# Block 0's second norm: transposed by VectorE squares and ScalarE moves instead of TensorE

### Which function is being tuned?

```python
x = hidden_states                                  # (2, 2048, 512)
n = layernorm(x)
i = silu(n @ Wi) * sigmoid(-(n @ Wf))
a = sigmoid(n @ Wf)
o = scan(h[t] = a[t] * h[t-1] + i[t])              # along the sequence
o = o * rsqrt(mean(o * o) + eps) * g_norm_weight * silu(n @ Wg)
x = x + o @ Wo
n = layernorm(x)                                   # the second norm
w = top2(softmax(n @ gate_w.T)), renormalised, * 16
x = x + n @ W.T + sum over experts of w[e] * (n @ A[e].T) @ B[e].T
```

### Which lines change?

`transposed_by_pe` is now true of the last block alone. Block 0's second norm so goes through `norm2_apply` with a VectorE transpose for each tile and through `x2_moves`, `x2_hi` and `x2_lo` in step 1; the sixteen TensorE transposes of that step, with their `t2_hi` and `t2_lo`, are gone. The places of the moves in ScalarE's order of step 1 differ from those of the other steps, and one weight split of VectorE stands elsewhere. Counts of semaphores follow.

```diff
--- before.py
+++ after.py
@@ -148,11 +148,11 @@
         def transposed_by_pe(b):
 
 
-            return is_block(b, 0) or is_block(b, NBLK - 1)
+            return b is not None and b.j == NBLK - 1
 
         def bank_t2(b, n):
 
-            return tp[1] if n % 2 else tp[0] if is_block(b, 0) else bank[QG]
+            return tp[1] if n % 2 else bank[QG]
 
 
         T1_FIRST = [tp[1], tp[0], main[0], main[1]]
@@ -410,7 +410,9 @@
             def x2_moves(b, i, groups):
 
 
-                act.wait_ge(s_x2sq, NT * (b.j - 1) + (i + 1) * NT // 2)
+                act.wait_ge(s_x2sq, NT * b.j + (i + 1) * NT // 2)
+                if is_block(b, 0) and i == 1 and 0 in groups:
+                    act.wait_ge(s_wlo, DVE_ALL - 1)
                 for q in groups:
                     for r in range(NSQ):
                         src = xn[q * SQ:(q + 1) * SQ, i * NT // 2:(i + 1) * NT // 2, :].rearrange(
@@ -420,11 +422,11 @@
                         nc.scalar.activation(dst, src, ACT.Copy).then_inc(s_x2mv, 1)
 
             def x2_hi(b, i):
-                act.wait_ge(s_x2mv, MOVES * (b.j - 1) + (i + 1) * MOVES // 2)
+                act.wait_ge(s_x2mv, MOVES * b.j + (i + 1) * MOVES // 2)
                 nc.scalar.activation(half_of(x2T_h, i), moved[i], ACT.Copy).then_inc(s_t2hi, NT // 2)
 
             def t2_hi(b, n):
-                act.wait_ge(s_t2, n + 1 + (0 if is_block(b, 0) else NT))
+                act.wait_ge(s_t2, n + 1)
                 nc.scalar.activation(tile_of(x2T_h, n), by_chunk(bank_t2(b, n)), ACT.Copy).then_inc(s_t2hi, 1)
 
             def forget(b, c):
@@ -530,12 +532,14 @@
                     forget(now, c)
                     if prev is None and c == 1:
                         split_weights(G_FFN01)
-                    if moves and c == 0:
+                    if moves and c == 0 and prev.j > 0:
                         x2_moves(prev, c, (0, 1))
                     put(now, c)
+                    if is_block(prev, 0) and c == 0:
+                        x2_moves(prev, c, (0, 1))
                     if moves and c == 1:
                         x2_moves(prev, c, (0, 1))
-                    if moves and c == 0:
+                    if moves and c == 0 and prev.j > 0:
                         x2_moves(prev, c, (2, 3))
                     if prev is None and c == 0:
                         split_weights(G3)
@@ -553,9 +557,6 @@
                         hw_hi(prev)
                     if moves and c == 1:
                         x2_moves(prev, c, (2, 3))
-                    if is_block(prev, 0) and c == 1:
-                        t2_hi(prev, 2)
-                        t2_hi(prev, 3)
                     if c == 2 and prev is None:
                         norm1_squares(nxt)
                     elif c == 2 and nxt is not None:
@@ -564,8 +565,7 @@
                     if c == 0 and prev is None:
                         norm1_sums(prev, nxt)
                     if is_block(prev, 0) and c == 0:
-                        t2_hi(prev, 0)
-                        t2_hi(prev, 1)
+                        x2_moves(prev, c, (2, 3))
                     og_hi(now, c)
                     if moves and c < 2:
                         x2_hi(prev, c)
@@ -766,14 +766,12 @@
                 if n == 0:
                     if is_block(b, 0):
                         dve.wait_ge(s_wlo_pool, POOL_ALL)
-                    elif is_block(b, 1):
-                        dve.wait_ge(s_t2, NT)
                     else:
-                        dve.wait_ge(s_x2mv, MOVES * (b.j - 1))
+                        dve.wait_ge(s_x2mv, MOVES * b.j)
                     if not by_pe:
                         dve.wait_ge(s_sq, NK * b.j + NK)
                 elif not by_pe:
-                    dve.wait_ge(s_x2sq, NT * (b.j - 1) + n)
+                    dve.wait_ge(s_x2sq, NT * b.j + n)
                 dve.wait_ge(s_rstd2, NT * b.j + n + 1)
                 dst = xn[:, n, :] if by_pe else o[:, :]
                 nc.vector.tensor_scalar(dst, x1[:, n, :], mv2[:, n, 0:1], rstd2[:, n:n + 1],
@@ -829,15 +827,11 @@
                     scan(now, c)
                     if prev is not None and c == 3:
                         hw_lo(prev)
-                    if is_block(prev, 0) and c == 1:
-                        t2_lo(prev, 2)
-                        t2_lo(prev, 3)
                     if prev is None and c == 0:
                         split_weights(G3)
                     gated(now, c)
                     if is_block(prev, 0) and c == 0:
-                        t2_lo(prev, 0)
-                        t2_lo(prev, 1)
+                        split_weights(G_FFN2)
                     og_lo(now, c)
                     if prev is not None and not transposed_by_pe(prev) and c < 2:
                         x2_lo(prev, c)
@@ -847,8 +841,6 @@
                         split_wo()
                     if prev is None and c == 2:
                         split_weights(G_FFN3)
-                    if is_block(prev, 0) and c == 0:
-                        split_weights(G_FFN2)
                     if is_block(prev, 0) and c == 1:
                         split_weights(G_B)
                     if c == 2 and nxt is not None:
@@ -912,9 +904,7 @@
 
             def norm2_transposes(b, n):
 
-                if n == 0 and is_block(b, 0):
-                    pe.wait_ge(s_x1, NT)
-                elif n == 1:
+                if n == 1:
                     pe.wait_ge(s_ms, NSQ * (b.j + 1))
                 elif n > 1:
                     pe.wait_ge(s_t2lo, NT * b.j + n - 1)
@@ -1034,14 +1024,8 @@
                 projection(now, 0, QI)
                 projection(now, 0, QG)
                 projection(now, 1, QF)
-                if is_block(prev, 0):
-                    norm2_transposes(prev, 0)
-                    norm2_transposes(prev, 1)
                 projection(now, 1, QI)
                 projection(now, 1, QG)
-                if is_block(prev, 0):
-                    norm2_transposes(prev, 2)
-                    norm2_transposes(prev, 3)
                 for q in range(3):
                     projection(now, 2, q)
                 if prev is not None:
```

### What did one profiled run look like?

How to read it: one execution, slowest core, us unless ns; L and a number is a source line. 1 busy time by engine, 2 the same in 40 slices (tenths; PEclk the granted TensorE clock), 3 DMA queues, 4 the chain that set the end, 5 groups by cost and what they waited for, 6 DMA issues and landing times.

```text
span 524.6 us, 7248 instructions
## 1 busy us (share of the span) xinstructions
PE 515.6 (98%) x2598; PEld 440.6 (84%) x2598; DVE 416.8 (79%) x795; ACT 281.9 (54%) x620; POOL 56.0 (11%) x71
## 2 busy tenths in 40 slices
PE   7999899999999999999999999999999999999997
PEld 7878688898898888988889988889888888898887
DVE  7779997699668987789758997689966898678573
ACT  5686235521996149941699207973199623973020
POOL 3030210012000120002100020000300012000110
PEclk9999899999999999999999999999999999999999
DMA  7821040011301231012400114002140110000202
GB/s 260 324 99 43 0 161 0 33 69 46 135 2 41 81 121 40 1 42 81 161 0 1 61 62 160 1 1 102 26 156 1 41 73 8 1 1 2 80 1 80
DMA packets 15796, 34.07 MB, mean 65 GB/s; under 512 B 1680, under 2 KB 1680, under 8 KB 15632
## 3 DMA queue, kind: packets, MB, share of 16 engines
q1 hardware_dynamic: 15760, 33.61, 17.6%
HBM read 25.18 MB, written 8.42 MB: 64 GB/s over the span
## 4 chain that ended last, share of the span: by engine, by line
PE 88%; DVE 6%; DMA 3%; ACT 1%; issue 1%; SPq 0%; DVEq 0%; ACTq 0%
PE psum_m L899 10%; PE psum_m L900 10%; PE psum_m L901 10%; PE psum_f L899 5%; PE psum_f L901 5%; PE psum_f L900 5%; PE psum_i L900 5%; PE psum_i L901 5%; PE psum_i L899 5%; PE psum_g L900 5%; PE psum_g L899 5%; PE psum_g L901 5%; PE psum_t L899 3%; PE psum_t L901 3%; PE psum_t L900 3%; DMA x_seq<-in_x 2%
## 5 line engine op out<-in xcount | busy, mean ns | idle before, releaser
L899 PE MATMUL psum_m<-wffn_h,x2T_h 128*128 128x324 f32 x188 | 59.2, 315 | 0.0
L438 ACT ACTIVATE decay<-psum_f 128x512 f32<-128x512 f32 x32 | 18.6, 583 | 74.4 <-PE psum_f L901 73.9
L900 PE MATMUL psum_m<-wffn_l,x2T_h 128*128 128x324 f32 x188 | 58.3, 310 | 0.0
L901 PE MATMUL psum_m<-wffn_h,x2T_l 128*128 128x324 f32 x188 | 58.2, 310 | 0.0
L899 PE MATMUL psum_f<-xnT_h,wproj_h 128*128 128x512 f32 (+1 forms) x132 | 52.4, 397 | 2.3 <-DVE xnT_l L634 2.2
L901 PE MATMUL psum_f<-xnT_h,wproj_l 128*128 128x512 f32 (+1 forms) x132 | 51.7, 392 | 0.0
L900 PE MATMUL psum_f<-xnT_l,wproj_h 128*128 128x512 f32 (+1 forms) x132 | 51.7, 391 | 0.0
L899 PE MATMUL psum_g<-xnT_h,wproj_h 128*128 128x512 f32 x128 | 50.7, 396 | 0.3 <-DVE gate L667 0.3
L899 PE MATMUL psum_i<-xnT_h,wproj_h 128*128 128x512 f32 x128 | 50.6, 396 | 0.0
L900 PE MATMUL psum_i<-xnT_l,wproj_h 128*128 128x512 f32 x128 | 50.6, 395 | 0.0
L900 PE MATMUL psum_g<-xnT_l,wproj_h 128*128 128x512 f32 x128 | 50.6, 395 | 0.0
(11 more groups left out here) (182 smaller groups left out, 1246.4 us busy)
## 6 DMA issues: line engine op xcount, KB each, us to landing
x_seq<-in_x SPq DMA_DIRECT2D x7, 1024.0 KB, 5.4
xT<-in_xT SPq DMA_DIRECT2D x7, 1024.0 KB, 7.6
out<-outb SPq DMA_DIRECT2D x28, 256.0 KB, 2.0
stats_bc<-stats_row SPq DMA_DIRECT2D x7, 512.0 KB, 3.5
x_seq<-in_x SPq DMA_DIRECT2D x4, 256.0 KB, 3.3
x<-in_wo SPq DMA_DIRECT2D x1, 1024.0 KB, 6.2
out<-x SPq DMA_DIRECT2D x4, 256.0 KB, 2.0
x<-in_wproj SPq DMA_DIRECT2D x3, 256.0 KB, 4.0
```

Source lines behind the costliest of these rows:

```text
L438: nc.scalar.activation(decay[:, :], bank[QF][:, :], ACT.Sigmoid).then_inc(s_decay, 1)
L899: nc.tensor.matmul(dst, lh, rh, start=start and t == 0, stop=False)
L900: nc.tensor.matmul(dst, lh, rl, start=False, stop=False)
L901: last = nc.tensor.matmul(dst, ll, rh, start=False, stop=stop and t == len(terms) - 1)
```

### What were the times without the change?

| what | before |
|---|---|
| time, median of 3 | 526.24 us |
| profiled execution | 526.38 us, span 524.6 us |
| PE (TensorE) busy | 515.6 us, 98% |
| DVE (VectorE) busy | 416.8 us, 79% |
| ACT (ScalarE) busy | 281.9 us, 54% |
| POOL (GpSimd) busy | 56.0 us, 11% |
| chain that ended last | PE 88%, DVE 6%, DMA 3%, ACT 1% |

### What did the forecast say?

The prediction took TensorE, busy 98% of the span, to bound the kernel: 526.2 + 6.6 (later first expert product) + 1.2 (slow start) is 534.0 us, range 530.5 to 536.5.

### Faster or slower?

New time over old: 1.0165, so slower.

The changed kernel takes 534.92 us (median of six runs, 532.93 to 535.96) against 526.38 us for the kernel before (also six runs): 1.0165 times as long, 95% interval 1.0147 to 1.0184, so 8.5 us slower. The profiled execution took 535.41 us, with a span of 533.6 us.

The account below looks back on a forecast made before the run.

Parts of the forecast that it names:

- TensorE sets the end and has no slack behind block 1: Behind block 1's first expert product TensorE has no slack, so the kernel's end moves as much as that product, 6.6 us.
- The forecast's own terms, 6.6 and 1.2: Added to 526.2 us: 6.6 us for block 1's later first expert product, and 1.2 us more, giving 534.0.
- The four transposes hold up the scan, and so ScalarE's first square, to about 3.3 us later in block 1: In block 1 VectorE's four transposes precede the scan, so ScalarE's first square goes from 72.60 to about 75.9.
- ScalarE's fixed order then delays the bank of column 2: In block 1 ScalarE's work behind the square ends with column 1's forget sigmoids near 82.6; TensorE wants that bank near 79.5.
- The first expert product waits for the last weight split, queued behind the second half's split: In block 1 VectorE's last weight split follows its second-half split; the product starts near 94.7, not 88.12, 6.6 us later.
- Moves two weight splits: The prediction's account of the change: besides VectorE's transposes and ScalarE's moves, it moves two weight splits.
- The slow start behind that wait, 1.4 us by the prediction's reading, enters the sum with 1.2: Block 1's second stall may cost the slow start of 1.4 us once more; the sum adds 1.2 us.
- It stands about 3 us: In block 1 TensorE wants column 2's bank near 79.5, gets it near 82.6 and waits about 3 us.
- the other outcome that the prediction named, 524.6 us: If moves fit ScalarE's idle time without delaying the sigmoids, only the removed 1.6 us count; the kernel ends at 524.6.
- The prediction's claim that the moves fit in block 2 because the norm is ready early: In block 2 the same moves fit, because the second norm is ready before they are wanted; no size given.

### Why was the prediction right, and where it missed?

The forecast was 534.0 us; measured were 534.92, against 526.38 for the kernel before. The main cause is the order in which ScalarE and VectorE do block 0's second norm in block 1: it leaves TensorE standing for 2.9 us at column 2's projections and for 3.5 us at the first expert product, with a slow start of 1.6 us behind the latter. With the second lot of moves put ahead of the square, and the last weight split moved forward, the same work took 526.80 us. With the changed order kept and each lot of eight moves cut to one short copy, all four VectorE transposes still ahead of the scan, it took 526.77 us: the transposes alone are not the cost, and the loss takes both, lots of 3.5 us and that order.

- **TensorE sets the end and has no slack behind block 1.** Right. The first projection behind the expert products starts 9.04 us later (95.17 to 104.21), and the span is 9.0 us longer. The forecast's own terms, 6.6 and 1.2, make 7.8 us; the trace has 6.47 and 1.61 for them, 8.08 together. The other 0.96 us arose ahead of block 1, where the change does nothing.
- **The four transposes hold up the scan, and so ScalarE's first square, to about 3.3 us later in block 1.** Right: counted from the start of block 1, the square moved from 12.95 us (72.60 - 59.65) to 16.03 (76.64 - 60.61), by 3.1 us.
- **ScalarE's fixed order then delays the bank of column 2.** Right: it was to be freed 22.95 us into the block (82.6) and was at 22.76 (83.37 - 60.61). Moving one lot of moves into the 2.7 us in which ScalarE had stood ahead of the square cut TensorE's wait there from 2.90 to 0.25 us and the time to 532.06 us.
- **The first expert product waits for the last weight split, queued behind the second half's split.** Right: the forecast was 6.6 us, the trace has 6.47. With that split alone moved forward the wait was gone, and the kernel took 531.90 us. The half of the norm that the product multiplies had been ready 11.8 us before it started (83.73 to 95.55), and the product does not use this split's result either: it waits for the count of all of VectorE's weight splits. A kernel in which it waits for one split fewer was not run. "Moves two weight splits" is a misreading: the diff moves one, and the last one keeps its place, with the second half's split new ahead of it.
- **The slow start behind that wait, 1.4 us by the prediction's reading, enters the sum with 1.2.** Right in kind, a little small: the four products took 8.66 us instead of 7.05. The windows view of the changed kernel over them (the stretch and its length in us; busy time and instructions of PE, PEld, DVE, ACT and POOL; granted clock; DMA share; GB/s) has a mean granted clock of 0.86 of full speed:

```profile
92.00:104.00 12.00, 8.52 (x48) 8.48 (x48) 10.25 (x24) 8.06 (x21) 0.00 (x0) 0.86 0.00 0
```

  Matmuls of 324 columns start 0.27 us apart up to 98.93 and 0.15 us behind it. From 95.50 to 98.90 the granted clock is 0.50, from 98.90 to 104.20 it is 1.00: the two levels of 1.2 and 2.4 GHz. The Trainium skill, "TensorE: Matmul & The Clock Gate", section "What's actually happening", knows these two levels and says that the clock follows how busy TensorE has lately been; the trace agrees here, as the slow stretch stands behind 3.5 us of waiting.
- **"It stands about 3 us" at column 2, named as the only wait ahead of the first product.** This step missed one. TensorE also waits 1.07 us at 77.45 for the output gate's bank, which VectorE frees only once the late scan is done. It costs nothing in the changed kernel, as the later chain hides it. It matters once the order is mended: with the second lot of moves and the last weight split both moved forward it is the largest of the new waits, and with 0.24 us at column 2 it leaves nothing of the 1.6 us that removing TensorE's transposes gives: the first expert product starts 28.66 us after block 1 does, against 28.47 before. So the other outcome that the prediction named, 524.6 us, could not come by placing the moves alone.

  That the stand at column 2 came out at 2.90 us, near the forecast, is luck. TensorE in the kernel before:

```profile
72.39 1.03 PE L910 MATMUL psum_t<-ident,xn 128*128 128x128 f32 x8
73.18 0.48 PE L899 MATMUL psum_i<-xnT_h,wproj_h 128*128 128x512 f32 x1
...
78.85 1.03 PE L910 MATMUL psum_t<-ident,xn 128*128 128x128 f32 x8
79.64 0.48 PE L899 MATMUL psum_f<-xnT_h,wproj_h 128*128 128x512 f32 x1
```

  It came to column 2 at 79.64, behind transposes that held it up by 0.79 us twice. Without them it would want the bank near 78.1 and not, as the prediction has it, near 79.5, and would stand some 4.5 us for a bank freed at 82.6. The missed wait fills most of the difference. The end does not depend on it, as the stand is hidden in the chain behind it.

The prediction's claim that the moves fit in block 2 because the norm is ready early was not tested, but the trace of the kernel before agrees: there the first lot starts 4.02 us after the block's projections (129.50 - 125.48), against 9.18 us in block 1 of the changed kernel (69.79 - 60.61), and TensorE waits for nothing in that block. The Trainium skill, "VectorE: DVE Perf Modes", section "The three transpose paths", says that VectorE transposes only 32x32 blocks and leaves a grid of them. This trace shows what the rest costs: 32 moves in four lots of 3.5 us, 14 us of ScalarE, against some 1.6 us of TensorE for the same block.

What stays open: with the split alone moved forward the gain was 3.0 us and not the 5.2 expected. The profiled execution shows a slow start of 1.4 us behind the wait at column 2 instead, but which waits are followed by one in the other executions, and where the rest of the 2.2 us went, is not shown. With the moves and the split both moved forward the kernel is 0.7 us slower than the one before by the medians, and 0.2 us from block 1's start to the first expert product; a reason that fits is under the last heading.

### What carries over to other kernels?

An instruction that nobody wants yet may stand anywhere in an engine's order, but one that a busy engine waits for takes on every delay ahead of it: a weight split of 0.7 us became a wait of 3.5 us because it was left behind work that had been slowed. When work moves to an engine that is busy 54% of the time, look for its idle stretch in that very block, and put the new work there and not behind a wait for another engine. Taking 1.6 us from the limiting engine is worth that much only if its next wait does not end later.

### What did the hardware show that was not expected?

A wait of given length is not always followed by the slow clock. Behind 2.2 us of waiting at the start of block 1 matmuls ran slow (0.42 to 0.43 us apart) in the traces of the kernel before, of the changed one, and of the changed one with the moves and the last weight split both moved forward. They ran at full speed (0.23 to 0.24 us apart) with the split alone moved, with the moves alone moved, and with each lot of moves cut to one short copy. Behind 2.9 us at column 2 they ran at full speed in the changed kernel (granted clock 1.00 from 83 to 92 us), and slow with the split alone moved (0.82 in the same stretch).

The slow start of block 1 need not cost anything: with moves and split both moved forward and with the lots cut short it is 28.66 us from block 1's start to the first expert product, with a slow start in the first and without in the second. In the second TensorE was sooner at the output gate and waited 2.15 us there for VectorE, in the first 1.07:

```profile
77.22 0.50 PE L896 MATMUL psum_g<-xnT_h,wproj_h 128*128 128x512 f32 x1 [2.15 <-DVE gate L672]
```

The kernel before had no wait at the output gate in block 1, and its executions differ by the clock: ten with a granted clock of 0.999 or more took 525.4 us on average, nine with less 526.6. With moves and split both moved forward five of each kind took 526.7 and 526.9. That fits with a small loss of the better order against the kernel before, but was not tested.
